# Pair norm's sums taken per chunk in a feature-major last layer, and chunks turned and scaled by TensorE at the end

## The edit

In the last layer the weights become the stationary operand of the product, so that a chunk comes out with a feature on each partition and its 512 nodes along the row: 2 matmuls of 512 columns instead of 8 of 128. ScalarE rectifies a chunk out of PSUM and keeps its sum over the row, then squares it, shifted by the mean of the first chunk, and keeps the sum of the squares; both for chunk c - 1 stand between the staging copy and the evictions of chunk c. ScalarE's loop over the chunks of this layer is unrolled. At the end VectorE makes the mean from the eight sums, and the sum of squares about the mean from the shifted squares and the distance between shift and mean. ScalarE takes the mean off each chunk, while TensorE sums the squares over the partitions, GpSimd takes the power and VectorE scales the identity by it. TensorE multiplies each 128 x 128 piece of a chunk with that diagonal, which turns it back to a node on each partition and scales it; VectorE's residual adds that from PSUM.

```diff
-        act3 = convx[:].rearrange("p t h f -> p (t h f)")[:, 0:NT * D].rearrange("p (t d) -> p t d", t=NT)
+        act3 = convx[:].rearrange("p t h f -> p (t h f)").rearrange("p (c n) -> p c n", n=GW)
...
-        mean_c = rows[:, 14, 0:D]
+        scale_diag = rows[:, 14, 0:P]
...
-        pn = sb("pn", [P, 4])
+        pn = sb("pn", [P, 12])
+        y_sum = sb("y_sum", [P, NG])
...
+            def features_out(s, w, c, slot):
+                pe.wait_ge(s["xT_copied"], c + 1)
+                pe.wait_ge(s["sT_copied"], c + 1)
+                if not (isinstance(c, int) and c < 2):
+                    pe.wait_ge(s["taken"], c - 1)
+                nc.tensor.matmul(ps[:, 4 + slot, :], w[:, 0, :], xT[:, slot, :], start=True, stop=False)
+                nc.tensor.matmul(ps[:, 4 + slot, :], w[:, 1, :], sT[:, slot, :], start=False, stop=True
+                                 ).then_inc(s["product"], 1)
             def product(s, w, c, slot):
+                if s is agg[1]:
+                    features_out(s, w, c, slot)
+                    return
...
-            pe.wait_ge(agg[1]["chain"], NG)
-            for j in range(GT):
-                last = nc.tensor.matmul(ps[:, 6, 0:D], ones_f[:], relu_sum[:, j * D:(j + 1) * D],
-                                        start=j == 0, stop=j == GT - 1)
-            last.then_inc(colsum, 1)
-            pe.wait_ge(squares, NG)
-            nc.tensor.matmul(ps[:, 7, 0:NG], ones_f[:], sq[:], start=True, stop=True).then_inc(total_made, 1)
+            pe.wait_ge(colsum, 1)
+            nc.tensor.matmul(ps[:, 7, 0:1], ones_f[:], pn[:, 8:9], start=True, stop=True).then_inc(total_made, 1)
+            pe.wait_ge(scale_ready, 1)
+            for i in range(NG):
+                pe.wait_ge(centred, i + 1)
+                for j in range(GT):
+                    cols = slice(j * P, (j + 1) * P)
+                    last = nc.tensor.matmul(ps[:, i, cols], act3[:, i, cols], scale_diag, start=True, stop=True,
+                                            skip_group_check=True)
+                last.then_inc(turned, 1)
...
-            def chunk(s, c, slot):
+            def chunk(s, c, slot, behind=None):
                 early = isinstance(c, int) and c < 2
                 if not early:
                     act.wait_ge(s["xT_made"], c - 1)
                 act.sem_inc(passed, 1)
                 nc.scalar.activation(xs[:, slot, :], xn[:, bass.ds(c * GT, GT), :].rearrange("p t d -> p (t d)"),
                                      ACT.Copy).then_inc(s["staged"], 1)
+                if behind and c:
+                    behind(c - 1)
                 act.wait_ge(s["summed"], c + 1)
                 if not early:
                     act.wait_ge(s["product"], c - 1)
...
                 act.wait_ge(s["xT_made"], c + 1)
                 nc.scalar.activation(xT[:, slot, :], ps[:, 2 + slot, :], ACT.Copy).then_inc(s["xT_copied"], 1)
-            for n, s in enumerate(agg):
-                act.wait_ge(l1_normed if n == 0 else agg[0]["normed"], NG)
-                if n == 1:
-                    act.wait_ge(agg[0]["product"], NG)
-                chunk(s, 0, 0)
-                chunk(s, 1, 1)
-                if n == 0:
-                    norm_before(s, 0)
-                with act.Fori(1, NG // 2) as i:
-                    chunk(s, 2 * i, 0)
-                    if n == 0:
-                        norm_before(s, 2 * i - 1)
-                    chunk(s, 2 * i + 1, 1)
-                    if n == 0:
-                        norm_before(s, 2 * i)
-                if n == 0:
-                    norm_before(s, NG - 1)
+            s = agg[0]
+            act.wait_ge(l1_normed, NG)
+            chunk(s, 0, 0)
+            chunk(s, 1, 1)
+            norm_before(s, 0)
+            with act.Fori(1, NG // 2) as i:
+                chunk(s, 2 * i, 0)
+                norm_before(s, 2 * i - 1)
+                chunk(s, 2 * i + 1, 1)
+                norm_before(s, 2 * i)
+            norm_before(s, NG - 1)
+            def rectify(c):
+                s = agg[1]
+                act.wait_ge(s["product"], c + 1)
+                nc.scalar.activation(act3[:, c, :], ps[:, 4 + c % 2, :], ACT.Relu, accum_out=y_sum[:, c:c + 1]
+                                     ).then_inc(s["taken"], 1)
+                act.wait_ge(s["taken"], c + 1)
+                if c == 0:
+                    act.wait_ge(first_mean, 1)
+                nc.scalar.activation(sq_junk[:, c, :], act3[:, c, :], ACT.Square, bias=pn[:, 4:5],
+                                     accum_out=sq[:, c:c + 1]).then_inc(squares, 1)
+            act.wait_ge(agg[0]["normed"], NG)
+            act.wait_ge(agg[0]["product"], NG)
+            for c in range(NG):
+                chunk(agg[1], c, c % 2, rectify)
+            rectify(NG - 1)
+            act.wait_ge(mean_ready, 1)
             for i in range(NG):
-                act.wait_ge(mean_copied, i + 1)
-                nc.scalar.activation(sq_junk[:, i, :], act3[:, i * GT:(i + 1) * GT, :].rearrange("p t d -> p (t d)"),
-                                     ACT.Square,
-                                     accum_out=sq[:, i:i + 1]).then_inc(squares, 1)
+                nc.scalar.activation(act3[:, i, :], act3[:, i, :], ACT.Identity, bias=pn[:, 5:6]).then_inc(centred, 1)
...
             def aggregate(s, c, slot):
                 dve.wait_ge(s["product"], c + 1)
-                if s is agg[1]:
-                    relu = act3[:, bass.ds(c * GT, GT), :].rearrange("p t d -> p (t d)")
-                    nc.vector.tensor_scalar(relu, ps[:, 4 + slot, :], 0.0, None, ALU.max).then_inc(s["taken"], 1)
-                    dve.wait_ge(s["taken"], c + 1)
-                    if isinstance(c, int) and c == 0:
-                        nc.vector.tensor_copy(relu_sum, relu).then_inc(s["chain"], 1)
-                    else:
-                        dve.wait_ge(s["chain"], c)
-                        nc.vector.tensor_tensor(relu_sum, relu_sum, relu, ALU.add).then_inc(s["chain"], 1)
-                    return
...
-            for s in agg:
-                aggregate(s, 0, 0)
-                aggregate(s, 1, 1)
-                with dve.Fori(1, NG // 2) as i:
-                    aggregate(s, 2 * i, 0)
-                    aggregate(s, 2 * i + 1, 1)
-            dve.wait_ge(colsum, 1)
+            aggregate(agg[0], 0, 0)
+            aggregate(agg[0], 1, 1)
+            with dve.Fori(1, NG // 2) as i:
+                aggregate(agg[0], 2 * i, 0)
+                aggregate(agg[0], 2 * i + 1, 1)
+            minus_c, minus_m, off = pn[:, 4:5], pn[:, 5:6], pn[:, 6:7]
+            dve.wait_ge(agg[1]["taken"], 1)
+            nc.vector.tensor_scalar(minus_c, y_sum[:, 0:1], -1.0 / GW, None, ALU.mult).then_inc(first_mean, 1)
+            dve.wait_ge(agg[1]["taken"], NG)
+            dve.wait_ge(first_mean, 1)
             link = linker(end_chain, 0)
-            link(nc.vector.tensor_scalar(mean_c, ps[:, 6, 0:D], 1.0 / N, None, ALU.mult))
-            for i in range(NG):
-                tiles = act3[:, i * GT:(i + 1) * GT, :]
-                nc.vector.tensor_tensor(tiles, tiles, mean_c.unsqueeze(1).broadcast_to([P, GT, D]),
-                                        ALU.subtract).then_inc(mean_copied, 1)
+            link(nc.vector.reduce_sum(pn[:, 7:8], y_sum[:], AX.X))
+            nc.vector.tensor_scalar(minus_m, pn[:, 7:8], -1.0 / N, None, ALU.mult).then_inc(mean_ready, 1)
+            dve.wait_ge(mean_ready, 1)
+            link(nc.vector.tensor_tensor(off, minus_c, minus_m, ALU.subtract))
+            link(nc.vector.tensor_tensor(pn[:, 9:10], off, off, ALU.mult))
+            dve.wait_ge(squares, NG)
+            link(nc.vector.reduce_sum(pn[:, 10:11], sq[:], AX.X))
+            nc.vector.scalar_tensor_tensor(out=pn[:, 8:9], in0=pn[:, 9:10], scalar=-float(N), in1=pn[:, 10:11],
+                                           op0=ALU.mult, op1=ALU.add).then_inc(colsum, 1)
             dve.wait_ge(total_made, 1)
-            link(nc.vector.reduce_sum(pn[:, 0:1], ps[:, 7, 0:NG], AX.X))
-            link(nc.vector.tensor_scalar(pn[:, 1:2], pn[:, 0:1], 1.0 / N, PAIR_EPS, ALU.mult, ALU.add))
+            link(nc.vector.tensor_scalar(pn[:, 1:2], ps[:, 7, 0:1], 1.0 / N, PAIR_EPS, ALU.mult, ALU.add))
             dve.wait_ge(pair_ready, 1)
+            nc.vector.tensor_scalar(scale_diag, ident_f[:], pn[:, 3:4], None, ALU.mult).then_inc(scale_ready, 1)
...
             def residual(i):
-                tiles = xn[:, i * GT:(i + 1) * GT, :]
-                return nc.vector.scalar_tensor_tensor(out=tiles, in0=act3[:, i * GT:(i + 1) * GT, :],
-                                                      scalar=pn[:, 3:4], in1=tiles, op0=ALU.mult, op1=ALU.add)
+                tiles = xn[:, i * GT:(i + 1) * GT, :].rearrange("p t d -> p (t d)")
+                dve.wait_ge(turned, i + 1)
+                return nc.vector.tensor_tensor(tiles, tiles, ps[:, i, :], ALU.add)
```

(11 more changed lines are left out.)

## The computation

```python
def pair_norm(x):
    x = x - jnp.mean(x, axis=0, keepdims=True)
    rownorm_mean = jnp.sqrt(jnp.mean(jnp.sum(x * x, axis=1) + EPS))
    return PN_SCALE * x / rownorm_mean

def _L3_gnn_ref(x, adj, weight, self_weight):
    support = x @ weight
    output = support + adj @ support
    output = output + x @ self_weight
    output = jax.nn.relu(output)
    return pair_norm(output)

x = _layernorm(x + _L0_gnn_ref(x, adj, L0_gnn_kernels, L0_gnn_att_kernels), axis=-1)   # attention, 2 heads
x = _layernorm(x + _L1_gnn_ref(x, adj), axis=-1)                 # mean over neighbours
x = _layernorm(x + _L2_gnn_ref(x, adj, L2_gnn_weight), axis=-1)  # x @ w_self + (adj @ x) @ w_agg
x = _layernorm(x + _L3_gnn_ref(x, adj, L3_gnn_weight, L3_gnn_self_weight), axis=-1)
```

## Baseline

| | |
|---|---|
| time, median of 3 runs | 887.71 us (887.59 to 887.98) |
| the profiled execution's own time | 888.17 us |
| its span in the profile | 886.3 us |
| TensorE matmul busy | 784.9 us (89%) |
| VectorE, ScalarE busy | 548.0 us (62%), 450.2 us (51%) |
| matmuls of the last two layers over adj (L572) | 25% of the chain that ended last |
| start of the last product, of the first residual | 849.88 us, 862.60 us |

### Profiler output for the unedited kernel

One profiled execution on the slowest core, in us unless ns is written; L12 is line 12 of the kernel. 1 busy time (PEld: TensorE's weight loads), 2 busy tenths in 40 slices (PEclk: granted clock), 3 DMA queues, 4 the chain that ended last, 5 costly groups with the idle time before them and its releaser, 6 DMA issues.

```text
span 886.3 us, 12323 instructions
## 1 busy us (share of the span) xinstructions
PE 784.9 (89%) x4582; PEld 343.9 (39%) x4582; DVE 548.0 (62%) x931; ACT 450.2 (51%) x637; POOL 459.6 (52%) x332
## 2 busy tenths in 40 slices
PE   6589898979789888998889999999999999999940
PEld 6111221212112111221114888875555545555530
DVE  4799999999999999999994343331121120100137
ACT  2778888779687796877963232211321321101024
POOL 1799999999899998998984010101000010000003
PEclk9799999999999998999999999999999999999985
DMA  9747989997989671630000374657575664855302
GB/s 162 84 64 135 103 98 115 131 138 125 95 152 102 96 104 44 144 74 1 1 1 13 97 189 125 162 135 150 116 170 95 146 139 95 163 123 116 74 0 95
DMA packets 249988, 92.40 MB, mean 104 GB/s; under 512 B 199313, under 2 KB 244049, under 8 KB 249937
## 3 DMA queue, kind: packets, MB, share of 16 engines
q1 hardware_dynamic: 236848, 74.75, 37.3%
q0 software_dynamic: 12672, 16.78, 20.6%
q10 hardware_dynamic: 416, 0.20, 0.1%
HBM read 89.59 MB, written 18.91 MB: 122 GB/s over the span
## 4 chain that ended last, share of the span: by engine, by line
PE 45%; DVE 31%; ACT 10%; issue 8%; POOL 3%; DMA 2%; POOLq 0%; DVEq 0%; SPq 0%; ACTq 0%
PE ps L572 25%; DVE xring L875 20%; PE ps L519 13%; ACT ps L652 7%; DVE ps L868 7%; POOL xring L385 2%; DMA xn<-in_x 2%; PE ps L593 2%; PE ps L594 2%; PE ps L479 1%; ACT xn L676 1%; PE ps L487 1%; PE ps L582 1%; POOL xring L417 1%; ACT mring L771 1%
## 5 line engine op out<-in xcount | busy, mean ns | idle before, releaser
L385 POOL TENSOR_TENSOR xring<-xring,mring 128x512 f32<-128x512 f32 (+1 forms) x256 | 400.3, 1597 | 20.6 <-DVE xring L875 19.5
L652 ACT ACTIVATE ps<-ea_row,e_bias,sc 128x512 f32<-128x512 f32 (+1 forms) x398 | 339.4, 892 | 87.1 <-DVE xring L875 86.9
L875 DVE SCALAR_TENSOR_TENSOR xring<-ea_row,floor_r,ps 128x1024 f32<-128x1024 f32 x256 | 317.8, 1279 | 6.1 <-DVE ps L868 0.5
L479 PE MATMUL ps<-xring,convx 128*64 128x512 f32 x1024 | 259.9, 630 | 59.0 <-POOL xring L385 52.5
L479 PEld LDWEIGHTS ps<-xring,convx 128*64 128x64 f32 x1024 | 64.1, 139 | 243.5 <-POOL xring L385 132.6
L372 POOL TENSOR_TENSOR rstd<-var,minus_half 128x4 f32<-128x4 f32 (+1 forms) x20 | 22.7, 1135 | 228.0 <-DVE var L897 228.0
L487 PE MATMUL ps<-xring,eb 128*32 128x512 f32 x1024 | 140.7, 622 | 0.0
L519 PE MATMUL ps<-parts_a,stream 128*128 128x257 f16 x1024 | 114.1, 274 | 0.0
L572 PE MATMUL ps<-stream,ea_row 128*128 128x512 fp8e4 x512 | 113.0, 379 | 0.0
L572 PE MATMUL ps<-stream,parts_a 128*128 128x512 fp8e4 x512 | 113.0, 379 | 0.0
L746 ACT ACTIVATE xring<-ps 128x512 f32<-128x512 f32 x16 | 9.6, 597 | 197.2 <-PE ps L572 197.2
(11 more groups left out here) (102 smaller groups left out, 361.4 us busy)
## 6 DMA issues: line engine op xcount, KB each, us to landing
stream<-adj SPq DMA_DIRECT2D x7, 2048.0 KB, 10.3
adj<-in_adj POOLq DMA_DIRECT2D x10, 1024.0 KB, 17.3
adj<-in_adj POOLq DMA_DIRECT2D x10, 512.0 KB, 12.0
ea_row<-a_rows SPq DMA_DIRECT2D x6, 512.0 KB, 5.1
xn<-in_x SPq DMA_DIRECT2D x4, 512.0 KB, 9.2
out<-xn SPq DMA_DIRECT2D x8, 256.0 KB, 2.1
stream<-adj SPq DMA_DIRECT2D x1, 1536.0 KB, 7.3
adj<-in_adj POOLq DMA_DIRECT2D x4, 256.0 KB, 15.3
```

The costliest lines, as they stand in the source:

```text
L385: nc.gpsimd.tensor_tensor(rest, rest, mask_of(n, cols), ALU.mult).then_inc(p_made, 1)
L479: last = nc.tensor.matmul(ps[c * F:(c + 1) * F, 4 + h, :], convx[:, u, h, :], xring[:, n % XB, r * GW:(r + 1) * GW], start=u == 0, stop=u ...
L652: nc.scalar.activation(e_half(h)[:, c0:c1], ea_row[:, b % 2, h, c0:c1], ACT.Exp, bias=e_bias[:, h, u:u + 1], scale=sc[:, h, u:u + 1]).then ...
L875: nc.vector.scalar_tensor_tensor(out=xring[:, n % XB, h * BW:(h + 1) * BW], in0=ea_row[:, b % 2, h, :], scalar=floor_r[:, h, u:u + 1], in1 ...
```

## Measured

Change in run time: -0.63%.

The kernel took 882.36 us (median of 4 runs, 882.04 to 882.42) against 887.65 us for the kernel before beside it: a ratio of 0.9937, 95% interval 0.9925 to 0.9949, 5.3 us or 0.6% faster. The profiled execution took 882.42 us, its span is 880.6 us (886.3 before), so the two spans differ by 5.7 us. That is 0.4 us more than the times do, because the profiled execution of the kernel before took 888.17 us, 0.5 us above its median.

A forecast was written before the change was run, and what follows sets the result against it. The prediction took one chain behind TensorE's last product to set the end. It summed 5.1 us (first residual) + 1.0 (wide product) - 1.9 (half clock) = 4.2 us gained: 883.5 us, between 881.2 and 885.5.

The forecast's parts named there:

- The first residual's distance: Behind the last product: first residual about 5.5 us after it instead of 10.65, 5.1 us gained; 0.9 later at half clock.
- The rectifying and square: Last chunk on ScalarE behind the last product: some 0.60 us each plus accumulator reads, 1.7 us with the hand-overs.
- total, power and scale: Ahead of the first turning: 1.8 us as before, taken from 860.83 to 862.60; 0.3 us more for the scaled diagonal.
- the full-clock term: Turning of a chunk on TensorE: eight matmul passes like the column sum's eight, 1.17 us at full clock.
- The clock: TensorE idles before the turning; at half clock first residual 0.9 us later, next ones about 1 us more; held likelier.
- The wide product: Last layer's product on TensorE: saves perhaps 0.1 to 0.2 us a chunk, some 1 us in all.
- The forecast way to a slower time: ScalarE, unrolled and waiting for products before its evictions, delays each chunk about 1 us: 891 us with TensorE at half clock; slower 0.03.

## Looking back

### Why the prediction was right

It said 883.5 us, range 881.2 to 885.5, and the kernel took 882.36, against 887.65 for the kernel before beside it. The direction and the mechanism held. The size was underestimated: 4.2 us forecast, 5.3 measured by the times and 5.7 by the two traces. Three terms of the sum were off, and one that counts was missing.

**The main cause.** The kernel is 5.3 us faster because two streams of work, each about 5 us long and running side by side, left the path behind the last product. Before, VectorE took the mean off eight chunks and ScalarE squared them one behind the other, from 855.1 to 860.8. After the change seven of the squares lie under TensorE's work on the last layer, where ScalarE was idle, and the subtractions, now on ScalarE, run from 853.05 to 858.04 beside the total, the power and the first turning. The first residual stood 10.65 us behind the last product before and 5.1 us after. Of the 10.65, 3.1 us led up to the first subtraction, 5.8 were the two streams, and 1.7 the total, its power and the scale. After the change 2.1 us lead up to the total, nothing stands for the streams, the total and what follows take 1.3, and 1.7 are new: the scaled diagonal and the turning of the first chunk. It took both streams: with only the squares put back behind the last chunk the kernel took 888.20 us, and with only the centrings put back ahead of the total 888.27 us, against 888.15 us for the kernel before on the same chip. Either stream alone cost as much as the whole change had gained: 4.9 to 5.0 us of its own, and 0.9 more because TensorE's clock had fallen by then.

**The first residual's distance: 6.4 us forecast, 5.1 measured.** The prediction had 5.5 us at full clock and 6.4 at half, which it held for likelier, and so a gain of 5.1 or 4.2; it was 5.5. Part of the difference is the clock (below), part the small steps. The rectifying and square cost 1.6 us as forecast (1.7). The step that missed is that the total, power and scale would take 1.8 us as before: they took 1.3 us, from the total's start at 853.66 to the scaled diagonal at 854.97. The 1.8 came from a stretch in which the clock stood at 0.50, where the total took 0.61 us; at 1.00 it took 0.40. That this is the clock and not the narrower matmul (one column instead of eight) is seen in the two runs with a stream put back: one column, clock at 0.50, 0.60 us. It also held the sum over eight chunks on VectorE, 0.2 us, which after the change is counted in the sums ahead of the total. A duration taken from a row carries the clock of that row with it. The turning of the first chunk went the other way, 1.4 us where the full-clock term had 1.17.

**The clock: the mechanism right, its cost split wrongly.** The prediction held that TensorE, idle between the product and the turning, would turn at half clock, at 0.9 us for the first residual and about 1 us for the next ones. The first residual lost only 0.2 us: its chunk was turned in 1.4 us (855.31 to 856.69), of which a good half at 1.00, as the clock was granted in full until just behind 856. That is in part luck, since the moment of the fall moves from run to run: in the run with the residual's operand from SBUF it came at 855.5, and the same chunk took 1.7 us (855.07 to 856.79). The later residuals then lost 1.1 us, as forecast. That this is the clock and not the issue of 64 passes is shown by the run with spare matmuls in the gaps: clock 1.00 throughout the turning, 7.41 us of it instead of 9.04, VectorE's wait for the second chunk 0.2 us instead of 1.0, and 0.97 of the 1.08 us back. That kernel took 880.92 us against 888.15 for the kernel before on that chip, which is 1.7 us less than the ratio gives the kernel after; 0.7 of the 1.7 came from an earlier start of the layer, ahead of the spare matmuls. In the two runs with a stream put back, where TensorE idled 7 us ahead of the total, the clock stood at 0.50 from the start of the turning and the first chunk took 2.1 us.

The Trainium skill, TensorE: Matmul & The Clock Gate, "What's actually happening", says that the clock of the array follows how busy it has lately been and knows only a full and a half rate. The traces agree: 1.00 while busy, 0.50 after idling, and back to 1.00 from about 859.6 us under the turning itself; values such as 0.54 and 0.61 are means of a window in which it changed (in windows of half a microsecond it is 0.66 from 856.0, 0.50 from 856.5 to 859.5, and 0.93 from 859.5).

**The wide product: half of what was forecast.** The prediction gave 0.1 to 0.2 us a chunk, some 1 us in all. From the first chunk's matmuls to the transposes of the last, the layer took 126.06 us before (722.49 to 848.55) and 125.58 after (722.67 to 848.25), 0.48 us for seven products, 0.07 each. The time from each chunk to the next is 15.97 us in all five kernels with the wide product and 16.04 in the kernel before. Two matmuls of 512 columns have as many columns as eight of 128; having fewer of them was worth these 0.07 us.

**The term that was missing: GpSimd's power, 0.7 to 0.9 us.** The prediction let everything behind the residuals stand. But VectorE waits for GpSimd's power of 128x12 at the end of each of the first two parts (0.73 us of idle time at the first of these waits before, 0.42 after), and that power took 2.70 us before and 2.27 after. VectorE runs two residuals beside it. With the residual's operand read from SBUF again, all else as after, the power took 2.65 us and the end 0.75 us longer. So most of that gain comes from one operand standing in PSUM; what is left between 2.65 and 2.70 was not tried. The Trainium skill, SBUF — State Buffer, "SBUF: two separate sides", has a mechanism that fits: a VectorE instruction with two SBUF inputs contends with a GpSimd instruction that reads SBUF, for a pair of ports that both use. The traces agree with the pairing. The same section has whichever starts first hold the pair for its whole instruction, the other fully blocked. Here the power, begun 0.17 us behind the first of two residuals, took 0.4 us longer, and the second residual, which starts inside the power, was not held back: the two took 1.30 us (1.28 with one operand in PSUM). On what it costs, the measurement decides.

**The forecast way to a slower time** was that ScalarE, unrolled and waiting for each product ahead of its evictions, would delay each chunk by 1 us. It did not: the chunks came 0.07 us closer together. A product lies a quarter of the way into the next chunk's matmuls, so the rectifying and square are done (838.1 to 839.6 for the last but one) some 9 us ahead of the eviction at 848.45.

Summed as the span shows it: 5.55 for the first residual, 0.4 from the loop and the last product (with a start 0.2 later), 0.9 at the end, less 1.1 for the clock, is 5.7 us. The forecast had 4.2 for the first residual, 1.0 for the loop, nothing at the end, and 1.0 less for the clock. The loop's overestimate of 0.6 us hid part of the 2.2 us by which the first residual and the end were underestimated.

### What to carry to other kernels

Where two engines work through the same chunks one behind the other, taking one stream off the path may gain nothing, as either one did here: look for both, one to be done earlier (a shifted square needs no final mean) and one to run beside a chain of small steps. If the work that follows is TensorE's, count the idle time ahead of it: filling 3.3 us of gaps with 13 matmuls that nobody reads was worth 1.1 to 1.2 us in the trace. When a duration is borrowed from a row for a sum, look at what clock and what neighbours that row had.

### What the runs showed of the hardware

- The granted clock fell just behind 856 us in both kernels, although TensorE had stood idle since 854.7 in the one, and in the other had been turning since 855.3. In the experiments in which it fell ahead of or under the turning, it did so between 855.5 and 856.9 us. In the kernel after it came back at about 859.6 us, with TensorE busy since 855.3. With the clock at 0.50 ahead of the turning, as in the run with the squares at the end, it was back at 0.91 in the window from 866 to 868 us, after some 6 us of turning.
- A GpSimd tensor_tensor of 128x12 from SBUF took 2.27 us beside VectorE instructions with one operand in PSUM, and 2.65 beside the same instructions with both operands in SBUF. The VectorE pair took 0.02 to 0.03 us more of its 1.2.
- ScalarE's square with a bias from a tile took a step of 0.71 us for each chunk of 128x512 (853.01, 853.71, 854.42 in the run with the squares at the end), where the square without one took 0.61 before. The accumulator read of 0.19 us added nothing to the 0.71 us that such a square itself lasts. The centrings, which keep no sum, last as long each (0.71 us) but follow each other in steps of 0.62.
